# The weights' product of the expert tiles moves from GpSimd to VectorE

### Which function is being tuned?

```python
topk_idx, w, _scores = _route(xf, router_w, correction_bias)   # 4 of 16 experts, in 2 of 4 groups
combine = jnp.zeros((S, E), xf.dtype).at[jnp.arange(S)[:, None], topk_idx].add(w)
g = jnp.einsum('sc,ech->esh', xf, gate_w)
u = jnp.einsum('sc,ech->esh', xf, up_w)
h = jax.nn.silu(g) * u
hw = h * combine.T[:, :, None]
routed = jnp.einsum('esh,ehc->sc', hw, down_w)
return (shared_out + routed).reshape(B, T, C)
```

### What does the change do?

The product of the hidden values with the four weights of each row is issued by VectorE, directly behind the product of gate and up, and waits there for that product by the same semaphore. VectorE's own wait for `weighted`, ahead of the product of gate and up, goes. GpSimd's program of a tile keeps the scatter of the result and, in seven tiles, the padding.

```diff
@@ gpsimd
-        def weigh_mid(t):
-            q = t % 2
-            pool.wait_ge(product_done, t + 1)
-            need(pool, mid_turned, t - 1)
-            nc.gpsimd.tensor_tensor(hid[:, q, D:2 * D].rearrange("p (e n) -> p e n", e=4),
-                                    hid[:, q, 0:D].rearrange("p (e n) -> p e n", e=4),
-                                    xs[:, t % XS, D:D + 4].unsqueeze(2).to_broadcast([P, 4, D // 4]), ALU.mult
-                                    ).then_inc(weighted, 1)
...
         for t in range(ALL_TILES):
-            weigh_mid(t)
             if t >= 2:
                 scatter_result(t - 2)
@@ vector
         def mid(t):
             q = t % 2
             dve.wait_ge(tile_silu, t + 1)
-            need(dve, weighted, t - 1)
             tt(hid[:, q, 0:D], gate_ps[q][:, D:2 * D], silu[:, q, 0:D], ALU.mult).then_inc(product_done, 1)
+
+        def weigh_mid(t):
+            q = t % 2
+            need(dve, mid_turned, t - 1)
+            dve.wait_ge(product_done, t + 1)
+            tt(hid[:, q, D:2 * D].rearrange("p (e n) -> p e n", e=4),
+               hid[:, q, 0:D].rearrange("p (e n) -> p e n", e=4),
+               xs[:, t % XS, D:D + 4].unsqueeze(2).to_broadcast([P, 4, D // 4]), ALU.mult).then_inc(weighted, 1)
...
         for t in range(ALL_TILES):
             mid(t)
+            weigh_mid(t)
             if t == 0:
                 low_tile(1)
```

### Where does the old version spend its time?

One profiled execution on the slowest core, in us unless ns is written; L12 is line 12 of the kernel. 1 busy time (PEld: TensorE's weight loads), 2 busy tenths in 40 slices (PEclk: granted clock), 3 DMA queues, 4 the chain that ended last, 5 costly groups with the idle time before them and its releaser, 6 DMA issues.

```text
span 1457.7 us, 37596 instructions
## 1 busy us (share of the span) xinstructions
PE 1366.9 (94%) x11076; PEld 1148.5 (79%) x11076; DVE 1035.9 (71%) x4620; ACT 947.4 (65%) x3316; POOL 683.3 (47%) x830
## 2 busy tenths in 40 slices
PE   3899999999999999998699999999889999999997
PEld 2788888888888888886588888878767878887786
DVE  2699999999999999998477777787643444444443
ACT  1688888889888898888455555545334444444443
POOL 3223332233322332320245454455478888887787
PEclk9799999999999999999799999999989999999999
DMA  1010000110000010000022222222336666666565
GB/s 54 13 26 25 26 21 18 26 26 25 21 19 25 25 25 18 23 24 6 8 78 84 80 90 78 74 79 93 119 79 99 100 100 98 101 99 100 100 97 77
DMA packets 66867, 83.12 MB, mean 57 GB/s; under 512 B 10192, under 2 KB 59760, under 8 KB 66544
## 3 DMA queue, kind: packets, MB, share of 16 engines
q0 software_dynamic: 32384, 47.29, 17.3%
q1 hardware_dynamic: 34288, 33.43, 8.2%
HBM read 33.94 MB, written 46.74 MB: 55 GB/s over the span
## 4 chain that ended last, share of the span: by engine, by line
PE 32%; POOL 9%; DMA 4%; issue 4%; DVE 2%; ACT 1%; POOLq 0%; ACTq 0%; DVEq 0%
PE gate_ps L1088 6%; PE up_ps L1088 6%; PE out_ps L1100 6%; POOL out L984 6%; PE gate_ps L1148 5%; DMA out<-silu,xs 4%; PE out_ps L1172 3%; POOL hid L971 2%; PE misc_ps L1054 2%; PE misc_ps L1047 1%; PE up_ps L1161 1%; PE aux_ps L1070 1%; POOL expert_rows L941 0%; PE aux_ps L1134 0%; PE misc_ps L1134 0%
## 5 line engine op out<-in xcount | busy, mean ns | idle before, releaser
L659 ACT ACTIVATE probs<-probs,neg_max 128x128 f32<-128x128 f32 x1024 | 396.5, 391 | 23.7 <-DVE recip L484 15.2
L984 POOL DMA_INDIRECT out<-silu,xs x140 | 220.6, 1576 | 37.4 <-issue 22.1
L476 DVE CUSTOM_DVE_ANT_0 probs<-scores_ps,mask 128x128 f32<-128x128 f32 x1024 | 228.1, 281 | 11.4 <-issue 11.0
L1148 PE MATMUL gate_ps<-ffn_hi,xT 128*128 x560 | 212.2, 420 | 3.4 <-DVE xT L1425 3.4
L228 POOL TENSOR_TENSOR rstd<-var_eps,minus_half 128x2 f32<-128x2 f32 x32 | 23.2, 725 | 403.7 <-DVE var_eps L533 403.7
L659 ACT ACTIVATION_READ_ACCUMULATOR probs<-probs,neg_max 128x1 f32 x1024 | 194.4, 190 | 0.0
L344 PE MATMUL turn_ps<-ident,probs 128*128 128x128 f32 x1024 | 150.7, 281 | 9.2 <-ACT probs L659 6.7
L941 POOL DMA_INDIRECT expert_rows<-rows,slot_int x128 | 125.9, 984 | 39.5 <-issue 30.3
L344 PEld LDWEIGHTS turn_ps<-ident,probs 128*128 128x128 f32 x1024 | 114.7, 142 | 29.6 <-issue 25.4
L1536 ACT ACTIVATE silu<-gate_ps 128x256 f32<-128x256 f32 x140 | 54.0, 385 | 123.2 <-PE gate_ps L1148 123.2
L1432 DVE TENSOR_TENSOR hid<-gate_ps,silu 128x256 f32<-128x256 f32 x140 | 59.4, 424 | 104.0 <-ACT silu L1536 103.9
(11 more groups left out here) (196 smaller groups left out, 3640.4 us busy)
## 6 DMA issues: line engine op xcount, KB each, us to landing
xs<-expert_rows SPq DMA_DIRECT2D x140, 132.0 KB, 2.6
out<-h SPq DMA_DIRECT2D x16, 512.0 KB, 2.9
piece<-in_ffn_w SPq DMA_DIRECT2D x32, 144.0 KB
out<-silu,xs POOLq DMA_INDIRECT x140, 3.9
expert_rows<-rows,slot_int POOLq DMA_INDIRECT x128, 2.4
probs<-in_attn_w SPq DMA_DIRECT2D x1, 1024.0 KB, 5.2
emb_rows<-in_emb,idx_pair POOLq DMA_INDIRECT x64
a_rows<-in_lora_a,idx_pair POOLq DMA_INDIRECT x64
```

What stands on the lines that cost most here:

```text
L476: last = nc.vector.tensor_tensor_reduce(probs[:, 4 * g + j, :], scores_ps[g][:, j * P:(j + 1) * P], mask[:], 1.0, NEVER, ALU.add, ALU.min, ...
L659: last = nc.scalar.activation(probs[:, j, :], probs[:, j, :], ACT.Exp, bias=neg_max[:, j:j + 1], scale=-1.0, accum_out=sums[:, j:j + 1])
L984: nc.gpsimd.indirect_dma_start(out=out_d, out_offset=at, in_=silu[:, t % 2, D:2 * D], in_offset=None, compute_op=ALU.add).then_inc(result_ ...
L1148: mm = nc.tensor.matmul(gate_ps[t % 2][:].rearrange("p (w n) -> p w n", w=2), xT[:, 0, a, k, at:at + P], both_w[b][:, :, k, bass.ds(column ...
```

### What were the times without the change?

| | |
|---|---|
| time, median of 3 runs | 1457.44 us (1455.51 to 1460.88) |
| profiled execution: its own time | 1459.4 us |
| profiled execution: its span | 1457.7 us |
| mean granted TensorE clock | 0.979 |
| busy in the span: PE, DVE, ACT, POOL | 94%, 71%, 65%, 47% |
| busy from 1100 to 1200 us: PE, DVE, ACT, POOL | 97.44, 42.51, 47.94, 81.38 us |
| POOL, weights' product (L971) | x140, mean 662 ns, 92.6 us |
| POOL, result scatters (L984) | x140, mean 1576 ns, 220.6 us |
| ACT, result copies (L1546), from 1065 us on, waiting for scatters' DMA | 36.0 us in 37 waits, longest 2.0 us |
| PE, second turn (L1161), from 1065 us on, waiting for the weights' product | 4.3 us in 5 waits |
| PE, down matmuls (L1172), from 1065 us on, waiting for the low part | 9.6 us in 13 waits |

### What was predicted before the run?

TensorE sets the pace undisturbed (2.61 us a tile), GpSimd almost as slow and far slower while laying pads. 7.5 us in the padding plus 4.6 us behind it, about 12 us: 1457.4 - 12 = 1445 us, 1439 to 1453 in 8 of 10.

### Did it help?

The edit saved 0.93% of the run time.

The kernel after takes 1443.91 us (median of 6 runs, 1442.71 to 1444.37), the kernel before 1457.72 us in the same comparison (6 runs, 1453.96 to 1460.88): a ratio of 0.9907, 95% interval 0.9892 to 0.9923, or 13.8 us (11 to 16 us by the interval). The profiled execution after took 1442.8 us, its span is 1441.1 us, its mean granted clock 0.982.

The account below looks back on a forecast made before the run.

Parts of the forecast that it names:

- a term that was too large: Tiles with padding: an estimated 3.2 us a tile instead of 4.31 over 7 tiles, 7.5 us gained.
- scatters that land earlier and tiles that come at TensorE's pace: Behind the padding: GpSimd drops out of the chain, tiles come at 2.61 to 2.62 us, 131 x 0.035 = 4.6 us gained.
- runs almost as slowly: Undisturbed tiles: GpSimd, weighing 0.61 us and issuing a scatter 1.59 us with gaps, nearly as slow as TensorE's 2.61 us.
- 7 x 1.1: Tiles with padding: 7 tiles times the saving of each, given as 7.5 us.
- The scatter at 1101.15 us: Kernel before: counted as tile 8's, the end of 7 padding tiles at 4.31 us each.
- the estimate of 3.2 us a tile: Stretch with pads: the pace expected after the change, instead of 4.31 us a tile.
- a hole of 0.64 us: VectorE idle from 1205.74 to 1206.39, between product of gate and up and a later low part; takes the 0.42 us product.
- The way to slower that the prediction named: VectorE's hole overfills, low parts come late, TensorE waits 0.15 us in 140 tiles: 21 us lost, 1466 us; chance of slower 0.06.

### Why was the prediction right?

The tiles are cut here at the adding scatters of their results, counted from 0. "The padding" is the stretch from scatter 1 to scatter 8, in which GpSimd also scatters padding rows; "the steady tiles" are the 131 from scatter 8 to scatter 139; "the stage" is all from the first silu of the tiles to the end.

**The main cause.** The kernel became 13.8 us faster (1457.7 to 1443.9 us, ratio 0.9907) because GpSimd no longer makes a product ahead of each scatter. The largest part, 6.1 us, lies in the steady tiles, and there it is the order that counted: with an unread product of the same size put back on GpSimd ahead of each scatter (and none on VectorE) these tiles took 354.3 us, as in the kernel before; with the same product behind each scatter 349.8 us, with none 351.8 us, and in the kernel after 348.2 us. A scatter now starts 0.25 us earlier behind its copy (median 0.66 for 0.91 us). The copy of two tiles later, which needs the same buffer, comes 2 x 2.63 = 5.26 us behind; that leaves a scatter, by this estimate, 4.6 us to land in time where it had 4.35, and landings took 3.9 us in the median and up to 5.5. So fewer copies come too early: 11 waited for a landing instead of 29, for 9.6 us in all between 1100 and 1420 us instead of 25.0. TensorE's recorded waits for the low parts behind them fell from 6.2 to 3.3 us; that is about half of the gain, and the traces do not divide the rest. The smaller parts are the padding, 2.1 us, where GpSimd's shorter turn counted and not the order, and the first two tiles, 3.4 us, where TensorE had waited for the product itself.

**Direction, time and range.** Forecast: 12 us less, 1445 us, between 1439 and 1453. Measured: 1443.9 us. That the sum came so near is in part luck: a term that was too large and one that was missing cancelled, as told below.

**The steady tiles.** The prediction gave them 4.6 us, by scatters that land earlier and tiles that come at TensorE's pace. They gave 6.1 us, and the mechanism was the right one. What was loose is the word that GpSimd "runs almost as slowly": its busy time was not the limit, since with the product behind the scatter it is as busy and the tiles are not slower. Nor is it the pace of every tile that changed: the median tile took 2.63 us before and after, near TensorE's 2.61, and the mean fell from 2.70 to 2.66 because fewer tiles were late (over 2.75 us: 29 of 128 before, 18 after).

**The tiles with padding.** This is the term that was mis-sized: 7.5 us forecast, 2.1 us measured. (The prediction's own 7 x 1.1 is 7.7; that changes little.) One part of it is a miscount. The scatter at 1101.15 us of the kernel before was tile 9's and not tile 8's, and the one at 1448.49 us tile 137's and not the last; the pace before was 3.97 us a tile in the padding and not 4.31, behind it 2.70 and not 2.65. The other part is the estimate of 3.2 us a tile: it became 3.67. GpSimd's work still sets the time there: both kernels with the unread product on GpSimd and none on VectorE took 27.7 us for this stretch, whether ahead of the scatter or behind it, as the kernel before did (27.8), and the three without a product on GpSimd there 25.3 to 25.8 us. Why the gain is smaller than the product's 0.61 us a tile and its gap is open. A reason may be that the numbering of padding rows waits for the padding before it to land (2.5 us, median), which now comes sooner in its turn; that was not tested.

**What was left out.** The first two tiles, 3.4 us. In the kernel before, their products stood behind GpSimd's last scatters of token rows, and TensorE sat idle 2.39 us for the first. The forecast didn't look ahead of the padding. In all seven kernels in which TensorE doesn't wait for GpSimd in these tiles, the way from the first silu to scatter 1 took 11.4 to 12.6 us, against 15.85 before; among them are two in which an unread product stands in that same place on GpSimd and VectorE makes none (12.1 and 12.3 us), so it is TensorE's wait that cost the time. This missing term and the oversized one cancelled: 3.4 + 2.1 + 6.1 - 0.3 = 11.3 us in the stage, against 12 forecast. The rest of the 13.8 us lies inside the interval of the ratio, 11 to 16 us.

**VectorE's side.** Forecast: the product takes 0.42 us and falls into a hole of 0.64 us. It takes 425 ns, and the low parts behind the hole start as soon as before, 0.03 us after ScalarE's high parts; without any product the ratio is 0.9912 beside 0.9907. It costs nothing that can be measured. The way to slower that the prediction named (late low parts, 0.15 us in each tile) did not come, but a kernel with products on both engines at once shows how near it was: there VectorE's took 879 ns, no longer fitted, the low parts came 0.16 us behind the high parts, and the kernel took 1466.4 us, against 1459.3 of the kernel before on that chip.

**What stays open.** The stretches come from one trace of each kernel. Where VectorE's product is undisturbed, the three kernels with scatters that start early lie between 348.2 and 351.8 us in the steady tiles, the three with a product ahead of the scatter between 354.3 and 357.0. The two groups do not overlap, but the 6.1 us are good to some 3 us only. That the copy's wait for a landing is the whole way by which the order acts is read from the traces; a kernel with a third buffer for results, whose copies would hardly wait, was not run.

### What carries over to other kernels?

An engine that issues transfers others wait for should issue them first: ask not only how busy it is, but what stands ahead of the issue in its program. Here a product on that engine behind the scatter cost the steady tiles nothing that could be measured (349.8 us, 351.8 without any), and the same one ahead of it cost 4.5 us (354.3). That product was an unread one; whether the real weights' product could stay on GpSimd behind the scatter was not run. Before crediting an engine for its share of the chain of waits (GpSimd had 46% of it in the faster of those two runs, 1105 to 1420 us), put its work back in another place; and look at the first pass of a loop by itself, where its instructions may queue behind the stage before.

### What did the runs show of the hardware?

Two products with both operands in SBUF, one on GpSimd (0.61 us) and one on VectorE, started within 0.02 us of each other in a kernel with both: GpSimd's kept its 0.61 us and VectorE's took 0.87 us instead of 0.42. What held it is seen over all tiles of that trace: in 125 of the 132 in which the two overlap, VectorE's ended 0.27 to 0.30 us after GpSimd's did, also where GpSimd's took 1.04 us (VectorE's then took 1.31); in the 8 without overlap it took 0.42 to 0.43 us. The product of gate and up, with an operand in PSUM, stayed at 424 ns in the same kernel. The Trainium skill, "SBUF — State Buffer", section "SBUF: two separate sides", says that VectorE with two SBUF inputs and a GpSimd operation that reads SBUF take one pair of ports as an exclusive lock, and that the loser blocks until the other is done. The trace agrees in that VectorE's end follows GpSimd's end; of its 0.42 us some 0.28 came behind that end, and about 0.14 us still ran beside GpSimd's. In the kernel after, GpSimd makes no such product beside VectorE's, and that one keeps its 425 ns beside the scatters' issue.
